# Normalising the routed rows on VectorE instead of ScalarE in a mixture-of-experts slot loop

## The diff under test

`xs` of a slot is computed by VectorE (`tensor_scalar`, multiply and add with two per-row scalars) in place of ScalarE (`activation` with scale and bias). In each step of VectorE it stands ahead of `done_rows`, `res` and `hid`. `xs` has four buffers in place of two.

```diff
+    XS = 4
...
-        xs = sb("xs", [128, 2, 128])
+        xs = sb("xs", [128, XS, 128])
...
         # ScalarE, step2, between xsT and hidT
-                if in_slots(s, 0):
-                    j = t
-                    act.wait_ge(slot_loaded[j.of(RING)], j.uses(RING, 16, 16))
-                    row = tl[:, j.of(RING)]
-                    act.activation(xs[:, j.of(2)], row[:, 0:D], ACT.Identity, bias=row[:, SHIFT:SHIFT + 1],
-                                   scale=row[:, RSTD:RSTD + 1]).then_inc(xs_ready, 1)
...
             # VectorE
             def step2(t, s):
+                if in_slots(s, 0):
+                    j = t
+                    dve.wait_ge(slot_loaded[j.of(RING)], j.uses(RING, 16, 16))
+                    row = tl[:, j.of(RING)]
+                    dve.tensor_scalar(xs[:, j.of(XS)], row[:, 0:D], row[:, RSTD:RSTD + 1], row[:, SHIFT:SHIFT + 1],
+                                      ALU.mult, ALU.add).then_inc(xs_ready, 1)
...
             # TensorE
-                    pe.transpose(slot_bank(j)[:, 0:D], xs[:, j.of(2)], ident[:, :]).then_inc(xs_turned, 1)
+                    pe.transpose(slot_bank(j)[:, 0:D], xs[:, j.of(XS)], ident[:, :]).then_inc(xs_turned, 1)
```

## What the kernel has to compute

```python
h = _L0_tok_ref(x, L0_tok_weights)
h = h + _L0_attn_ref(_layernorm(h, axis=-1), ...)
h = h + _L0_ffn_ref(_layernorm(h, axis=-1), ...)

def _L0_ffn_ref(x, W1, b1, W2, b2, Wg, bg):
    ...
    idx = jnp.argmax(xf @ Wg + bg, axis=-1)
    for e in range(num_experts):                 # 8 experts
        h = jax.nn.relu(xf @ W1[e] + b1[e])      # 128 -> 256
        y = h @ W2[e] + b2[e]                    # 256 -> 128
        out = jnp.where((idx == e)[:, None], y, out)
```

## The kernel as it stood

| | |
|---|---|
| time, median of 3 | 352.62 us (352.19 to 352.66) |
| the profiled execution | 353.15 us, span 351.4 us |
| POOL, scatter of a slot (L571) | 70 x 973 ns |
| ScalarE, `xs` of a slot (L719) | 70 x 483 ns |
| ScalarE, `xsT` of a slot (L714) | 278 ns |
| VectorE, `res` of a slot (L1023), 128x128 | 70 x 292 ns |
| VectorE, `hid` of a slot (L1025), 128x256 | 417 ns |
| VectorE, `done_rows` of a slot (L1011), 128x128 | 292 ns |

### Its profile

The page is one execution under the profiler, slowest core; times in us unless marked ns, Lnnn a source line. Parts: engine busy times, 40 slices in busy tenths (PEclk is TensorE's granted clock), DMA queues, the critical chain, the costliest instruction groups (busy, mean ns, idle before and its releaser), DMA issues.

```text
span 351.4 us, 7014 instructions
## 1 busy us (share of the span) xinstructions
PE 315.5 (90%) x1711; PEld 226.1 (64%) x1711; DVE 274.5 (78%) x995; ACT 242.8 (69%) x713; POOL 257.7 (73%) x365
## 2 busy tenths in 40 slices
PE   7989999999999999999999988643999999999950
PEld 6446666666666666656656556442799999999940
DVE  0778899999999999999999997536577777777730
ACT  3667987887887887888887783631477777777720
POOL 4432858988988988988988987345777777777771
PEclk9999999999999999999999996895699999999995
DMA  5791011011011011011000000150136433333210
GB/s 144 227 301 34 1 30 54 17 51 55 17 51 54 18 53 52 16 54 53 9 31 23 10 31 22 37 125 16 52 94 159 110 101 100 102 100 86 61 38 0
DMA packets 28855, 22.77 MB, mean 65 GB/s; under 512 B 4243, under 2 KB 26390, under 8 KB 28688
## 3 DMA queue, kind: packets, MB, share of 16 engines
q1 hardware_dynamic: 24528, 14.03, 14.8%
q0 software_dynamic: 4288, 8.30, 7.1%
HBM read 13.42 MB, written 9.48 MB: 65 GB/s over the span
## 4 chain that ended last, share of the span: by engine, by line
PE 49%; POOL 23%; issue 9%; DVE 7%; ACT 5%; DMA 3%; SPq 1%; POOLq 0%; DVEq 0%; ACTq 0%
PE conv_bank L1150 8%; POOL routed L544 8%; POOL prod L536 5%; PE conv_bank L1273 5%; PE conv_bank L1300 4%; POOL norm L513 3%; POOL rows L513 3%; ACT m L632 3%; PE read_banks L1182 2%; PE read_banks L1273 2%; DVE prod L780 2%; PE y_bank L1173 2%; PE read_banks L1300 2%; PE conv_bank L1292 2%; PE y_bank L1192 2%
## 5 line engine op out<-in xcount | busy, mean ns | idle before, releaser
L1150 PE MATMUL conv_bank<-xT,tokw 128*128 128x500 f32 x224 | 108.3, 594 | 0.9 <-ACT xT L619 0.7
L571 POOL DMA_INDIRECT out_dram<-done_rows,tl x70 | 68.1, 973 | 22.6 <-issue 22.0
L780 DVE TENSOR_TENSOR prod<-conv_bank,xT 128x500 f32<-128x500 f32 x112 | 74.4, 667 | 7.0 <-ACT conv_bank L625 6.9
L544 POOL DMA_INDIRECT routed<-rows,row_at x64 | 63.7, 995 | 21.2 <-issue 20.9
L536 POOL TENSOR_TENSOR prod<-prod 128x500 f32<-128x500 f32 x48 | 60.2, 1254 | 9.6 <-DVE prod L780 7.0
L625 ACT ACTIVATE conv_bank<-conv_bank 128x500 f32<-128x500 f32 x112 | 62.2, 594 | 6.3 <-PE conv_bank L1150 6.1
L1150 PEld LDWEIGHTS conv_bank<-xT,tokw 128*128 128x128 f32 x224 | 37.7, 190 | 35.7 <-issue 21.9
L1023 DVE TENSOR_TENSOR res<-tl,b_s 128x128 f32<-128x128 f32 x70 | 20.5, 292 | 23.1 <-PE conv_bank L1273 9.0
L719 ACT ACTIVATE xs<-tl 128x128 f32<-128x128 f32 x70 | 33.8, 483 | 0.0
L632 ACT ACTIVATE m<-h_bank,norm 125x128 f32<-125x128 f32 x64 | 24.1, 457 | 9.1 <-POOL norm L515 9.1
L689 ACT ACTIVATE vs<-read_banks,rden 125x136 f32<-125x136 f32 x64 | 18.7, 375 | 14.4 <-DVE rden L864 14.4
(11 more groups left out here) (212 smaller groups left out, 781.4 us busy)
## 6 DMA issues: line engine op xcount, KB each, us to landing
tl<-routed SPq DMA_DIRECT2D x70, 65.5 KB, 1.9
x_in<-in_x_dram SPq DMA_DIRECT2D x16, 256.0 KB, 2.8
out_dram<-done_rows,tl POOLq DMA_INDIRECT x70, 2.3
w_s<-in_L_ffn_W_dram SPq DMA_DIRECT2D x1, 1024.0 KB, 6.2
w_s<-in_L_ffn_W_dram SPq DMA_DIRECT2D x2, 512.0 KB, 8.0
b_s<-in_L_ffn_b_dram SPq DMA_DIRECT2D x1, 1024.0 KB, 9.4
routed<-rows,row_at POOLq DMA_INDIRECT x64, 2.3
routed<-padding_rows SPq DMA_DIRECT2D x9, 65.5 KB
```

The lines of the kernel that those rows point to most:

```text
L544: pool.indirect_dma_start(out=routed, out_offset=bass.IndirectOffsetOnAxis(ap=row_at[:, g.of(2), j:j + 1], axis=0), in_=rows[:, g.of(2), j ...
L571: pool.indirect_dma_start(out=out_rows, out_offset=bass.IndirectOffsetOnAxis(ap=tl[:, j.of(RING), TOKEN:ROW].bitcast(UINT32), axis=0), in_ ...
L780: dve.tensor_tensor(prod[:, g.of(2), k].rearrange("p (b t) -> p b t", b=PER), w, xT[:, g.of(2), :, k:k + L], ALU.mult).then_inc(conv_mul, 1)
L1150: pe.matmul(bank_of_tap(g, k), tokw[:, k, :], xT[:, g.of(2), :, TAPS - 1:TX], start=True, stop=True).then_inc(conv_mm, 1)
```

## Timing with the edit

Slower: a run takes 0.61% more time than it did.

The changed kernel takes 354.72 us (median of 14, 351.65 to 356.8), the kernel before 352.18 us (median of 14): slower by 2.54 us. The ratio estimated over all these runs, which is not that of the two medians, is 1.0061, with a 95% interval of 1.0035 to 1.0088, or 1.2 to 3.1 us. The profiled execution took 355.75 us with a span of 354.0 us, 2.6 us more than the span before.

The account below looks back on a forecast made before the run. POOL's series of 70 scatters was taken to set the end; it starts about 2.7 us later and keeps its pace, so 352.6 + 2.7 = 355.3 us, range 353.8 to 357.8.

Parts of the forecast that it names:

- POOL bounds the slots: In the slots, POOL issues 70 scatters at 1.28 us each, hardly ever waiting; only the series' start or pace moves the time.
- The late start: At the slots' start, `xs` stands behind `begin_table(1)` on VectorE: first turn 3.9 us later, POOL's series about 2.7 us later.
- The slack of the second scatter: At the slots' start, the scatter after the second `done_rows` was said to have some 0.5 us to spare.
- the rest of POOL's series keeps its length: After its later start, POOL's series of scatters was said to keep its pace, 1.28 us each.
- What sets TensorE's pace: Mid-slots, ScalarE's `xsT` and `xs` form a ring with TensorE's turn, about 1.26 us a slot, which the change opens.
- VectorE's `xs`: In the middle slots, about 0.29 us added on VectorE, making some 1.2 us a slot, within POOL's 1.28.
- The risk that VectorE's new operation slows POOL's scatters: In the series of scatters, POOL slower beside VectorE's new operation: 0.04 us a scatter being 2.8 us, in the range's upper part.

## Looking back

### Why the prediction was right in its size, and where its steps missed

The second part of the kernel takes 70 slots of 128 rows through the engines. Of each slot the rows are normalised (`xs`), TensorE turns them (a transpose) and works out a first layer (`hid`) and a second, VectorE adds the residual (`done_rows`), and POOL writes the slot out by a scatter. Ahead of its first slot VectorE finishes a table of slots, in some ten short steps that hang on each other, and POOL the last writes of part 1.

The prediction was 355.3 us, 2.7 us above the 352.6 us of the kernel before. Over 14 runs each the medians are 354.72 and 352.18 us, 2.54 us apart. The main cause, shown by the runs: the first slots' normalisation moved behind the table of slots in VectorE's order, so the slots start late, and the series of scatters on POOL, which sets the end, starts 2.65 us later. With only the first four normalisations put back on ScalarE the kernel took 351.86 us against 352.34 us before; with only these four on VectorE it took 355.63 us; with all on VectorE, but the first three ahead of the table, 352.12 us. With nothing moved, but ScalarE's first normalisation held back until the table was done, it took 356.01 us.

- That POOL bounds the slots was right. The scatters follow each other every 1.277 us in long stretches of both traces (before 276.29 to 301.84 us in 20 scatters, after 270.57 to 301.21 us in 24), and the last is at 342.55 us before and 345.15 us after, 8.85 us ahead of the end both times. So there was no gain from the 483 ns a slot taken off ScalarE, and no loss from the 351 ns put on VectorE.
- The late start was right as a mechanism up to the first turn of the hidden layer. The first turn of a slot, before at 242.99 us, was put at 246.85 us and came at 246.92; two small misses cancel in this, as the table ended 0.19 us later than in the trace before, and from its end to the turn it was 0.53 us and not the 0.66 us that were added up. The first turn of `hid` was put at 250.85 and came at 250.93. TensorE waited 3.60 us for the first `xs`, which on VectorE started 0.04 us after the table's last step; before, ScalarE began it at 236.96 us, 9.24 us ahead of the end of the table. The Trainium skill calls VectorE's queue strictly first in, first out ("PSUM — Partial Sum Buffer", Engine vs sequencer instructions); the trace agrees with these 0.04 us.
- The slack of the second scatter was wrong. The prediction gave it 0.5 us to spare. It had none: from the end of the second slot's `done_rows` to its scatter it is 0.81 us before (253.56 to 254.37) and 0.81 us after (256.91 to 257.72), when POOL is seen to wait for it. The 0.5 us were those of the first scatter, which came 1.35 us after its `done_rows` before and 0.80 us after it now. So the first scatter moved by 2.65 us, but the second by 3.35 us, and not by 2.7; 0.19 us of this is the later table.
- That the rest of POOL's series keeps its length was wrong too, the other way. From the second scatter to the last it is 88.18 us before and 87.43 us after, 0.75 us less, and 3.35 less 0.75 is the 2.60 us by which the last scatter moved. The pace is the same; the difference lies in single pauses, for which the profile shows no cause. The longest stands between the 49th scatter and the 50th, 1.08 us longer than a usual step before and 0.43 us after (timeline of POOL, kernel before and kernel after):

```profile
316.98 0.98 POOL L571 DMA_INDIRECT out_dram<-done_rows,tl  x1 [1.39 <-issue]
...
319.62 0.98 POOL L572 DMA_INDIRECT out_dram<-done_rows,tl  x1 [0.73 <-issue]
```

- These pauses do not look random. In the three traces in which ScalarE normalises the steady slots (the kernel before, the one with only four normalisations on VectorE, the one with ScalarE held back) it is 88.17 to 88.26 us from the second scatter to the last, and in the three in which VectorE does, 86.98 to 87.45 us. So the move may also have given back 0.7 to 1.3 us in the steady slots. That is one trace for each kernel: no run tried what makes the pauses, and their cause stays open. That the forecast of 2.7 us came so close is in part luck: in the two traces, a slack that was not there and pauses that became shorter cancel. Of the other executions no trace tells.
- What sets TensorE's pace was wrong in part. The prediction took its 1.26 us a slot for a loop with ScalarE's `xsT` (the copy of the turned rows) and `xs`, which the change opens. Before, the turn did come 0.28 to 0.30 us after the end of its `xs` in most slots. After, `xs` is ready over 1 us ahead, and the turns are still 1.26 us apart, with TensorE busy for 10.00 of 10 us as before: so the loop was not what set the 1.26 us. What went is a longer step, of 1.27 to 1.44 us, in every fourth slot. It is there in all three kernels in which ScalarE normalises the steady slots, and in none of the three in which VectorE does (one of these has a single step of 1.34 us); how ScalarE's part makes it was not tried. From the sixth turn to the last a slot takes TensorE 1.274 us before and 1.257 us after in the mean. POOL's 1.277 us is above both, so this did not change the time, and that the prediction had said. But before the change TensorE was only 0.003 us a slot faster than POOL.
- VectorE's `xs` was put at 0.29 us and takes 0.351. VectorE is busy 8.68 of 10 us in the steady slots and keeps up, so the term had room.
- The risk that VectorE's new operation slows POOL's scatters did not come: 974 ns after, 973 before, at the same pace. The Trainium skill warns of such a case ("SBUF — State Buffer", Who interferes with whom): `tensor_scalar` can, where its operands meet the conditions, enter modes in which it locks GpSimd out of a port pair that they share, and a DMA from GpSimd's queue then waits for its descriptors. No run here shows such a wait.

### What to carry to other kernels

When work moves to another engine, look first at what stands ahead of it in that engine's order at the ends of the loop: an engine with room in the steady state may still be busy with something serial when the loop is to start. Where an engine issues a long series at a fixed pace up to the end, the start of that series sets the time, and relief for the other engines inside the loop does not make up for a late start. A few instructions put into a wait that the engine has anyhow (here three normalisations that take 0.85 us together, in a wait of 1.03 us ahead of the table) take the loss away without giving the move up. That made the move harmless and no more: 352.12 us against 352.34 us before is within the noise.

### What was not expected of the hardware

In these two traces the later start of the slots goes with a later rise of the TensorE clock: the granted clock between 250 and 260 us is 0.87 of full before and 0.70 after, after a stretch from 240 to 250 us in which TensorE was busy for 6.16 us before and 2.83 after. After, the clock is 0.50 of full (1.2 GHz) up to 256 us and 1.00 (2.4 GHz) from 257 us on; before, it is 0.50 up to 252 and 1.00 from 253. The two levels are seen in the turn of a slot: 0.42 us at 255.26 us and 0.27 us at 256.86 us after, 0.42 at 252.06 and 0.27 at 253.50 before. The second `done_rows` comes 1.97 us after the first, and in the steady slots they come 1.26 us apart, and so POOL had to wait a second time. Before, the second came 1.82 us after the first, but there POOL was still busy with the writes of part 1 when the first was done, and no wait showed.

POOL's fixed cost of a scatter is not the 0.97 us that its row shows, but 1.277 us from start to start. The 0.30 us of idle time between two rows is there also where the data had long been ready (the last scatter after comes 3.62 us after its `done_rows`), so a row's "idle" in this series is no room. And a scatter that waits for its rows starts 0.80 to 0.81 us after the instruction on VectorE that makes them has ended, as the first two scatters after the change show.
